# New engine orders and banks, one product on another engine, and reciprocals by exp(-ln) in an attention and FP4 feed-forward block

**Profile.** How to read it: one execution, slowest core, us unless ns; L and a number is a source line. 1 busy time by engine, 2 the same in 40 slices (tenths; PEclk the granted TensorE clock), 3 DMA queues, 4 the chain that set the end, 5 groups by cost and what they waited for, 6 DMA issues and landing times.

```text
span 129.6 us, 2439 instructions
## 1 busy us (share of the span) xinstructions
PE 123.9 (96%) x815; PEld 103.4 (80%) x815; DVE 119.5 (92%) x281; ACT 103.6 (80%) x268; POOL 115.6 (89%) x124
## 2 busy tenths in 40 slices
PE   3999999999998999999999999999999999999992
PEld 3998897665684766789989779786988799999992
DVE  2899999989999999999999999999999999998941
ACT  0499999999999999999896987299947999169240
POOL 5464989989999999999999999999999999999820
DMA  4995000000000000000200000004002000004022
GB/s 109 279 279 229 8 0 3 0 0 3 0 0 5 0 0 0 0 0 5 83 0 3 0 0 5 0 0 162 0 0 86 0 0 0 0 0 162 5 101 61
DMA packets 4364, 5.14 MB, mean 40 GB/s; under 512 B 577, under 2 KB 2433, under 8 KB 4353
## 3 DMA queue, kind: packets, MB, share of 16 engines
q1 hardware_dynamic: 3264, 4.44, 10.7%
q10 hardware_dynamic: 1088, 0.56, 1.4%
HBM read 2.90 MB, written 2.10 MB: 39 GB/s over the span
## 4 chain that ended last, share of the span: by engine, by line
PE 72%; ACT 17%; POOL 8%; issue 1%; DVE 0%; POOLq 0%
PE ps L592 17%; PE ps L520 11%; PE ps L517 10%; PE ps L574 8%; PE ps L582 5%; PE ps L638 5%; PE ps L384 4%; ACT xn L358 4%; PE ps L429 3%; PE ps L474 2%; PE ps L475 2%; ACT L523 2%; ACT silu_sb L523 2%; POOL kv L426 2%; PE ps L406 2%; ACT xn_t L380 2%
## 5 line engine op out<-in xcount | busy, mean ns | idle before, releaser
L592 PE MATMUL ps<-wd_t,hq_t 128*128 128x128 f32 x192 | 24.9, 275 | 0.0
L592 PEld LDWEIGHTS ps<-wd_t,hq_t 128*128 128x128 f32 x192 | 23.5, 192 | 1.1 <-ACT hq_t L578 0.2
L520 PE MATMUL ps<-wu_t,xq_t 128*128 128x352 f32 x64 | 23.6, 464 | 0.0
L570 POOL TENSOR_TENSOR hq<-qh,h_max 128x704 f32<-128x704 bf16 (+1 forms) x19 | 22.1, 1169 | 1.5 <-DVE qh L553 1.4
L540 POOL TENSOR_TENSOR yh<-h,h_r 128x704 f32<-128x704 f32 (+1 forms) x20 | 22.9, 1151 | 0.2 <-ACT h_r L537 0.2
L517 PE MATMUL ps<-wg_t,xq_t 128*128 128x352 f32 x64 | 22.5, 466 | 0.0
L426 POOL TENSOR_TENSOR kv<-kv 128x288 f32<-128x288 f32 x24 | 19.1, 800 | 0.5
L578 ACT ACTIVATE hq_t<-ps 128x384 f32<-128x384 f32 x32 | 15.1, 493 | 4.1 <-PE ps L574 4.1
L526 DVE TENSOR_TENSOR h<-silu_sb,ps 128x352 f32<-128x352 f32 x32 | 16.0, 509 | 0.3 <-ACT silu_sb L523 0.2
L469 POOL TENSOR_TENSOR o_codes<-kv,q_n 128x1024 f32<-128x1024 f32 x8 | 15.8, 1976 | 0.0
L531 DVE TENSOR_REDUCE h_max<-h 128x44 f32<-128x748 f32 (+1 forms) x20 | 15.0, 755 | 0.0
(11 more groups left out here) (118 smaller groups left out, 285.9 us busy)
## 6 DMA issues: line engine op xcount, KB each, us to landing
x_all<-x SPq DMA_DIRECT2D x8, 256.0 KB, 4.6
out<-out_sb SPq DMA_DIRECT2D x7, 256.0 KB, 2.0
out<-out_sb SPq DMA_DIRECT2D x4, 64.0 KB, 1.6
w_raw<-w_down ACTq DMA_DIRECT2D x1, 176.0 KB, 4.3
w_raw<-w_up ACTq DMA_DIRECT2D x1, 128.0 KB, 3.2
w_raw<-w_gate SPq DMA_DIRECT2D x1, 128.0 KB, 3.1
wqk_raw<-w_qkv ACTq DMA_DIRECT2D x1, 128.0 KB, 4.7
wqkv_t<-w_qkv ACTq DMA_DIRECT2D x1, 64.0 KB, 4.4
```

What stands on the lines that cost most here:

```text
L520: return nc.tensor.matmul(ps[:, k, 0:FF], xq_t[:, b % 2, t * P:(t + 1) * P], wu_t[:, :], start=True, stop=True)
L570: return nc.gpsimd.tensor_tensor(by_block(hq[:, b % 2, t:t + n, 0:FF], n), by_block(qh[:, b % 2, t:t + n, 0:FF], n), h_scales(b, t, n), AL ...
L592: last = nc.tensor.matmul(ps[:, k, t * P:(t + 1) * P], hq_t[:, b % 2, t, c * P:(c + 1) * P], wd_t[:, c * P:(c + 1) * P], start=(first and ...
```

**Timings so far.**

| what | value |
|---|---|
| time, median of 3 runs (lowest to highest) | 131.84 us (131.2 to 132.28) |
| span of the profiled execution | 129.6 us |
| that execution's own time | not recorded beside the span |
| granted TensorE clock | 1.000 |
| TensorE busy | 123.9 us (96%) |
| VectorE busy | 119.5 us (92%) |
| GpSimd busy | 115.6 us (89%) |
| ScalarE busy | 103.6 us (80%), with 13 table loads of 1283 ns |

**Reference program.**

```python
xn = _layernorm(x)
# attention: 16 heads of 8, two codes for each head
q, k = einsum(q, code) * scale, einsum(k, code) * scale
q = softmax(q, axis=-1) * scale
k_exp = exp(k - max(k, axis=tokens))
kv = cumsum(k_exp * v) / (cumsum(k_exp) + 1e-09)
xo = einsum('bhtc,bhtcd->bhtd', q, kv) @ w_out.T
# feed-forward: 128 -> 352 -> 128, every operand as quant(.)
def quant(x):                     # blocks of 16
    scale = max(max(abs(x)) / 6, 1e-12)
    return grid(x / scale) * scale
h = silu(quant(xn) @ quant(w_gate).T) * (quant(xn) @ quant(w_up).T)
out = x + xo + quant(h) @ quant(w_down).T
```

**Change tried.** The lists of all engines are in a new order, and most PSUM banks are given out anew. The start-up matmuls whose results nobody reads stay 37. Results are added into `x_all` and stored from there; `out_sb` is gone. `sx`, `silu_sb`, `k_max` and `k_negmax` now have two buffers. The product of v and exp(k) of batch 1 is made by VectorE from PSUM, as that of batches 0 and 7 was, without the copy of v. For batches 2 to 5 the scale of h's blocks is no longer a reciprocal of two tiles on VectorE with a copy on ScalarE: it is one logarithm and one exponential of four tiles on ScalarE, and two steps of VectorE. Its sign is negative, so the shift that follows adds where it subtracted. Tables are loaded by hand, nine times the exp and ln set and eight times the silu set.

```diff
+        def h_max_log(b, t, n):
+            return nc.scalar.activation(h_ln[:, b % 2, h_span(t, n)], h_max[:, b % 2, h_span(t, n)], ACT.Ln)
+        def h_guess(b, t, n, k):
+            return nc.scalar.activation(ps[:, k, h_span(t, n)], h_ln[:, b % 2, h_span(t, n)], ACT.Exp, scale=-1.0)
+        def h_ratio(b, t, n, k):
+            return nc.vector.scalar_tensor_tensor(out=h_p[:, h_span(t, n)], in0=ps[:, k, h_span(t, n)], scalar=GRID_MAX / SHADE, in1=h_max[:, b % 2, h_span(t, n)],
+                                                  op0=ALU.mult, op1=ALU.mult)
+        def h_inverse(b, t, n, k):
+            return nc.vector.scalar_tensor_tensor(out=h_r[:, b % 2, h_span(t, n)], in0=h_p[:, h_span(t, n)], scalar=2.0 * GRID_MAX / SHADE, in1=ps[:, k, h_span(t, n)],
+                                                  op0=ALU.subtract, op1=ALU.mult)
...
-        def h_shift(b, t, n, k):
+        def h_shift(b, t, n, k, side=ALU.subtract):
...
+                                                  op0=ALU.add, op1=side)
...
-            return nc.vector.tensor_tensor(out_sb[:, b % 2, :], x_all[:, b, :], ps[:, k, :], ALU.add)
+            return nc.vector.tensor_tensor(x_all[:, b, :], x_all[:, b, :], ps[:, k, :], ALU.add)
...
             kv_prefix(0, 2).then_inc(prefix2_done, 1)
+            pool.wait_ge(qx_done, 2)
+            x_dequant(1).then_inc(xq_done, 1)
             pool.wait_ge(prefix2_done, 1)
             kv_prefix(0, 3).then_inc(prefix3_done, 1)
-            pool.wait_ge(kexp_done, 2)
-            kv_products(1).then_inc(kvm_done, 1)
...
-            pool.wait_ge(kvm_done, 1)
+            pool.wait_ge(wr_done, 3)
+            w_scaled(2).then_inc(wy_done, 1)
+            pool.wait_ge(kvmpsum_done, 2)
             kv_prefix(1, 1).then_inc(prefix1_done, 1)
...
-            pool.wait_ge(hr_done, 7)
-            h_scaled(2, 2, 2).then_inc(yh_done, 1)
...
+            pool.wait_ge(hinv_done, 1)
+            h_scaled(2, 2, 2).then_inc(yh_done, 1)
             h_scaled(2, 0, 2).then_inc(yh_done, 1)
```

More of the change, by code:

```diff
@@ L972, in _ @@
+            w_evict(1, 1).then_inc(wev_done, 1)
+            act.wait_ge(gate_done, 4)
+            silu(0, 2, 3).then_inc(silu_done, 1)
+            act.wait_ge(kvmpsum_done, 2)
+            q_relu(1, 6).then_inc(qrel_done, 1)
+            act.wait_ge(xqT_done, 2)
+            xq_evict(1, 0).then_inc(xqev_done, 1)
+            silu(0, 3, 4).then_inc(silu_done, 1)
+            act.wait_ge(xnt_done, 4)
+            act.wait_ge(wy_done, 3)
+            w_square(2, 2).then_inc(wsq_done, 1)
             act.wait_ge(stats_done, 8)
@@ new lines, in _ @@
+            act.wait_ge(oT_done, 3)
+            o_evict(2, 6).then_inc(ot_done, 1)
+            act.wait_ge(hlog_done, 1)
+            act.wait_ge(qx_done, 6)
+            h_guess(2, 0, 4, 5).then_inc(hguess_done, 1)
+            act.wait_ge(qkv_done, 5)
+            q_relu(4, 0).then_inc(qrel_done, 1)
+            act.wait_ge(xnT_done, 7)
+            x_evict(6, 6).then_inc(xnt_done, 1)
+            x_evict(5, 3).then_inc(xnt_done, 1)
+            act.wait_ge(hqT_done, 6)
+            hq_evict(1, 3, 4).then_inc(hqev_done, 1)
@@ new lines, in _ @@
+            xq_evict(6, 0).then_inc(xqev_done, 1)
+            act.wait_ge(oT_done, 4)
+            o_evict(3, 3).then_inc(ot_done, 1)
+            hq_evict(2, 2, 2).then_inc(hqev_done, 1)
+            act.wait_ge(xrec_done, 8)
+            x_rscale(7).then_inc(xr_done, 1)
+            act.wait_ge(yh_done, 10)
+            act.wait_ge(hqev_done, 9)
+            h_square(3, 2, 2, 2).then_inc(sqh_done, 1)
+            act.wait_ge(gate_done, 25)
+            silu(6, 3, 7).then_inc(silu_done, 1)
+            act.wait_ge(qh_done, 9)
@@ new lines, in _ @@
+            h_square(4, 2, 2, 2).then_inc(sqh_done, 1)
+            act.wait_ge(hqT_done, 14)
+            hq_evict(3, 1, 1).then_inc(hqev_done, 1)
+            act.wait_ge(gate_done, 28)
+            silu(6, 1, 0).then_inc(silu_done, 1)
+            act.wait_ge(xqT_done, 8)
+            xq_evict(7, 5).then_inc(xqev_done, 1)
+            act.wait_ge(hqT_done, 15)
+            hq_evict(3, 3, 6).then_inc(hqev_done, 1)
+            act.wait_ge(resid_done, 3)
+            act.wait_ge(xqev_done, 8)
@@ new lines, in _ @@
+            h_guess(5, 0, 4, 6).then_inc(hguess_done, 1)
+            den_log(4).then_inc(denlog_done, 1)
+            act.wait_ge(qkv_done, 7)
+            v_evict(6, 0).then_inc(vev_done, 1)
+            act.wait_ge(denlog_done, 5)
+            den_guess(4, 7).then_inc(denguess_done, 1)
+            act.wait_ge(hqT_done, 16)
+            hq_evict(4, 2, 2).then_inc(hqev_done, 1)
+            act.wait_ge(hqev_done, 16)
+            q_exp(5, 2).then_inc(qexp_done, 1)
+            q_relu(6, 0).then_inc(qrel_done, 1)
@@ new lines, in _ @@
+            act.wait_ge(hqT_done, 17)
+            hq_evict(3, 2, 6).then_inc(hqev_done, 1)
+            act.wait_ge(qh_done, 12)
+            act.wait_ge(yh_done, 13)
+            h_square(5, 0, 2, 4).then_inc(sqh_done, 1)
+            nc.scalar.preload_act_table_set(SILU_SET)
+            act.wait_ge(gate_done, 30)
+            silu(7, 1, 6).then_inc(silu_done, 1)
+            act.wait_ge(gate_done, 31)
+            silu(7, 2, 7).then_inc(silu_done, 1)
+            act.wait_ge(yh_done, 14)
+            act.wait_ge(qh_done, 13)
@@ new lines, in _ @@
+            k_max_tiles(1, 6).then_inc(kmax_done, 1)
+            w_floor(2).then_inc(wmax_done, 1)
+            dve.wait_ge(sx_done, 1)
+            x_round(0, 2).then_inc(qx_done, 1)
+            dve.wait_ge(x_in[6], 16)
+            x_stats(6).then_inc(stats_done, 1)
+            dve.wait_ge(kmaxT_done, 2)
+            k_max_negated(1, 4).then_inc(knegmax_done, 1)
+            dve.wait_ge(kexp_done, 1)
+            kv_products_psum(0, 0).then_inc(kvmpsum_done, 1)
+            dve.wait_ge(wmax_done, 3)
@@ new lines, in _ @@
+            w_reciprocal(2).then_inc(wrec_done, 1)
+            dve.wait_ge(sqx_done, 2)
+            x_shift(1, 4).then_inc(sx_done, 1)
+            x_absmax(2).then_inc(xabs_done, 1)
+            dve.wait_ge(sx_done, 2)
+            x_round(1, 4).then_inc(qx_done, 1)
+            dve.wait_ge(kexp_done, 2)
+            kv_products_psum(1, 6).then_inc(kvmpsum_done, 1)
+            q_sum(5).then_inc(qsum_done, 1)
+            dve.wait_ge(xabs_done, 3)
+            x_floor(2).then_inc(xmax_done, 1)
@@ new lines, in _ @@
+            x_floor(3).then_inc(xmax_done, 1)
+            dve.wait_ge(before_done, 1)
+            kv_total(0, 5).then_inc(kvtotal_done, 1)
+            dve.wait_ge(up_done, 2)
+            h_product(0, 2, 0).then_inc(h_done, 1)
+            dve.wait_ge(kvtotal_done, 1)
+            denominators(0, 5).then_inc(den_done, 1)
+            x_reciprocal(3).then_inc(xrec_done, 1)
+            dve.wait_ge(up_done, 3)
+            h_product(0, 0, 6).then_inc(h_done, 1)
+            h_product(0, 1, 1).then_inc(h_done, 1)
@@ new lines, in _ @@
+            q_sum(1).then_inc(qsum_done, 1)
+            h_reciprocal(1, 0, 2).then_inc(hrec_done, 1)
+            h_max_of(1, 2, 2).then_inc(hmax_done, 1)
+            dve.wait_ge(qsum_done, 3)
+            denominators(2, 1).then_inc(den_done, 1)
+            dve.wait_ge(yh_done, 2)
+            dve.wait_ge(up_done, 10)
+            h_product(2, 1, 0).then_inc(h_done, 1)
+            dve.wait_ge(up_done, 11)
+            dve.wait_ge(yh_done, 4)
+            h_product(2, 2, 5).then_inc(h_done, 1)
@@ new lines, in _ @@
+            x_absmax(6).then_inc(xabs_done, 1)
+            dve.wait_ge(sqx_done, 6)
+            x_shift(5, 5).then_inc(sx_done, 1)
+            dve.wait_ge(sx_done, 6)
+            x_round(5, 5).then_inc(qx_done, 1)
+            x_floor(6).then_inc(xmax_done, 1)
+            dve.wait_ge(down_done, 4)
+            residual(0, 4).then_inc(resid_done, 1)
+            dve.wait_ge(hguess_done, 1)
+            h_ratio(2, 0, 4, 5).then_inc(hratio_done, 1)
+            dve.wait_ge(hratio_done, 1)
+            h_inverse(2, 0, 4, 5).then_inc(hinv_done, 1)
@@ L1629, in _ @@
-            x_reciprocal(7).then_inc(xrec_done, 1)
+            k_max_negated(4, 6).then_inc(knegmax_done, 1)
+            dve.wait_ge(yh_done, 7)
+            h_product(4, 3, 5).then_inc(h_done, 1)
+            q_sum(2).then_inc(qsum_done, 1)
+            dve.wait_ge(qsum_done, 4)
+            denominators(3, 2).then_inc(den_done, 1)
+            dve.wait_ge(sqh_done, 7)
+            h_shift(2, 2, 2, 6, ALU.add).then_inc(sh_done, 1)
+            dve.wait_ge(sh_done, 7)
+            h_round(2, 2, 2, 6).then_inc(qh_done, 1)
@@ new lines, in _ @@
+            dve.wait_ge(denprod_done, 6)
+            den_reciprocal(5, 2).then_inc(denrec_done, 1)
+            dve.wait_ge(denrec_done, 6)
+            q_scaled(5, 2).then_inc(qn_done, 1)
+            k_max_tiles(7, 6).then_inc(kmax_done, 1)
+            h_reciprocal(6, 0, 2).then_inc(hrec_done, 1)
+            dve.wait_ge(up_done, 29)
+            h_product(7, 1, 1).then_inc(h_done, 1)
```

(157 more changed lines are left out.)

2017 lines of the change are left out of this document (875 added, 1142 removed).

**After the run.** Run time went up by 1.2%.

The changed kernel takes 133.56 us (median of 4 runs, 132.95 to 134.13); the kernel before, timed beside it, takes 131.67 us (4 runs, 131.20 to 132.28). The medians lie 1.9 us apart (quotient 1.0144); the ratio on record is 1.0124, with a 95% interval of [1.0081, 1.0166]. The profiled execution has a span of 131.6 us and an own time of 133.62 us.

A forecast was written before the change was run, and what follows sets the result against it. The prediction took TensorE's unbroken stretch, entered from GpSimd's part of the chain, as the bound. About 2 us come off, VectorE takes back part, leaving 1.5 us gained: 131.8 - 1.5 = 130.3 us, range 128.3 to 132.7.

The forecast's parts named there:

- the full middle: From 50 to 70 us TensorE, VectorE and GpSimd are full at once: busy for 20.00, 19.69 and 19.84 us.
- The end can only come sooner if TensorE reaches its unbroken stretch sooner: From about 40 us the chain runs over TensorE almost unbroken; matrix work being unchanged, only an earlier entry shortens the kernel.
- About 2 us come off the path: GpSimd carries the chain from about 31 to 40 us; losing batch two's product (1.98 us) brings TensorE's full stretch sooner.
- VectorE's bill: VectorE pays 1.37 us for products, saves 3.4 us of reciprocals, pays 1.8 us for new steps: about 0.2 us lighter.
- Four more table loads for little: ScalarE's four added loads, 5.1 us in all, lie behind 50 us, where it idles about 13 us; little counted.
- The way to the other side: Logarithm awaiting four tiles and a table load delays GpSimd 0.8 us in four batches: 133.5 us; slower by over 1%: 0.18.

**Why the prediction was wrong.**

The forecast was 130.3 us, 1.5 us faster, with a range of 128.3 to 132.7 us; the kernel takes 133.56 us, 1.9 us slower.

**The main cause.** The new lists lose time at both ends, and the full middle makes none of it up. At the start, TensorE's first transposes of x begin at 9.23 us instead of 8.14. Four matmuls of the code weights now stand ahead of them, with a wait of TensorE for its own start-up matmuls to end (0.69 us together); these start-up matmuls, whose results nobody reads, also lasted 0.40 us longer in the profiled execution. ScalarE waits 1.56 us for the transposes, and VectorE 0.9 us for ScalarE. After that ScalarE is idle for only 0.5 us from 16 to 50 us, and VectorE for only 2.0 us from 16 to 120 us. A run bears this out: with the transposes moved ahead and six start-up matmuls fewer, the changed kernel takes 132.65 us, and 0.9 us come back. The kernel before gains only 0.3 us from six start-up matmuls fewer.

At the end, from VectorE's last rounding step to the last instruction, the changed kernel takes 6.9 us and the kernel before 5.7, a difference of 1.2 us. With the shorter start-up the changed kernel ends its last rounding at 123.43 us, sooner than the kernel before (123.91), so what is left of the longer span lies in this tail. It is read from the traces, and no run tried to shorten it.

**"The end can only come sooner if TensorE reaches its unbroken stretch sooner": this step failed.** The chain of waits does enter TensorE sooner, at 37.2 us instead of 40.2 us, and the kernel ends later. With six of the unread matmuls in the middle left out, TensorE got ahead, waited 0.9 us for ScalarE at 40 to 44 us, and the kernel took 133.91 us, no less than with them. The chain of waits follows what came last at each step, and runs over whichever full engine happens to be last; it does not tell which engine's list sets the length. Up to about 25 us the runs point to ScalarE: two more copies there, 1.15 us, moved all that follows, and 1.2 us taken from VectorE near 21 us turned into a wait. Behind 50 us, where ScalarE has idle time, 1.2 us more work on VectorE cost 1.4 us; whether less work on TensorE would gain there was not tried. The Trainium skill, "Perfetto Trace Analysis", section "Identifying the Most-Contended Engine", says that the busy share of matmuls is no good measure of how near a kernel is to its limit, while for VectorE, ScalarE and GpSimd occupancy is a fair one. On TensorE these runs agree: at 95% busy it could be relieved of six matmuls, at 28.75 and 38.50 us, without gain.

**"About 2 us come off the path" by taking the product from GpSimd: mis-sized.** GpSimd became 1.3 us lighter in sum, but between 12 and 30 us its idle time rose from 1.07 to 4.47 us, most of it waits for ScalarE and VectorE: the relief fell where GpSimd had nothing else ready. That the move has a worth of its own is shown by putting the product back on GpSimd in the new order: 134.70 us, 1.1 us slower. So the direction held for this part, in the new order, at about half the size, and the new order took more at its two ends.

**VectorE's bill: right.** Reciprocals fell by 3.4 us, the two new steps cost 2.0 us, the products 1.2 us: -0.2 us, as forecast. With one reciprocal of four tiles on VectorE in place of logarithm, exponential and the two steps, VectorE has 1.2 us more to do and the kernel takes 134.93 us, 1.4 us more. But a trade that comes out even on a full engine gains nothing by itself.

**Four more table loads for little: no cost was seen.** All four lie behind 50 us, as forecast; there ScalarE's idle time up to 116 us fell from 13.2 to 6.8 us, while VectorE's idle time from 16 to 120 us stayed at 2.0 us. Every kernel that was run in the new order has all 17 loads, so none has priced them apart.

**The way to the other side named the right size and the wrong reason.** It gave 133.5 us by a logarithm that waits for four tiles and a table load, and so holds up GpSimd by 0.8 us in each of four batches. GpSimd's idle time from 50 to 116 us rose from 0.40 to 0.88 us in all. With logarithm and exponential taken out, and the wait for four tiles kept, the kernel got slower, not faster.

**What the prediction left out** is the order itself. It priced operations that were added, moved and removed, and put at nothing the first 16 us and the last 10, where the lists were also rearranged and each engine waits for single results: 0.9 us that a run gave back at the start, 1.2 us by the traces in the tail.

**What stays open.** With the short start-up in both, 1.1 us remain. 0.3 us of it lie outside the span, without a cause that the traces show. The rest is 0.8 us by the median spans and 0.4 us by the two profiled ones (130.3 and 129.9 us), where the changed kernel is 0.5 us ahead at the last rounding and 0.9 us slower behind it. In that tail the last rescaling on GpSimd waits behind another one, TensorE has more to do behind it, and the store ends later. No run tried the tail, and none tells the order of the transposes from the number of start-up matmuls.

**What to carry to other kernels.**

Where several engines are over 90% busy, neither the chain of waits nor the busy shares tell which list sets the length of a stretch. Give one engine work there, or take some away, and see whether the end moves. Then follow one instruction that both kernels have: when it runs, and how long it is from there to the end, tell on which side of it the time is lost. A relief of an engine counts only if it ends a wait that the others share. A reordered list is a cost of its own at the start, where one operation put ahead of the first useful result delays all that follows, and at the end, where the last results wait for one another.

**What the runs showed of the hardware.**

The records of the unread start-up matmuls (two for each) follow each other at about 0.21 us at first and about 0.11 us later, while the column of the granted clock reads 1.00 (2.4 GHz) all through the start-up. The spacing changed at about 6.0 us in the kernel before and at 5.6 to 6.9 us in the five kernels that share the changed start, so what stands behind these matmuls starts at another moment in each. The Trainium skill, "TensorE: Matmul & The Clock Gate", Part 1, tells that the moment of change varies from run to run; the trace agrees. In the three kernels with the transposes ahead it came at 8.1 to 8.3 us; with one profiled execution of each, the cause of that stays open. With 18 of them 4 runs of the changed kernel spread over 1.2 us, with 12 of them 12 runs over 0.5 us.

A table load takes 1283 ns, and the next function starts right behind it, as ScalarE shows in the kernel after:

```profile
20.97 1.28 ACT L982 ACT_TABLE_LOAD   x1
22.27 0.82 ACT L523 ACTIVATE silu_sb<-ps 128x352 f32<-128x352 f32 x2
```

The Trainium skill, "ScalarE: Activation LUTs", section "What ACT_TABLE_LOAD costs", counts a drain of about 1380 ns beside it; here the next function starts 1.30 us after the load does, and the measurement decides.

The time outside the span differs between builds, from 1.7 us (the kernel before, the one with reciprocals back, the one with two more copies) to 2.1 us (the changed kernel), without a cause that these traces show. A difference of 0.3 us between two builds can lie there.
